# TensorE's item registers in the expert stage: sixteen values loaded at every fourth step in place of eight at every second

### What does this kernel compute?

```
x = layernorm(x + attention(x, W_qkv))              # x: 32 x 256 x 128, f32
scores = softmax(x @ gate_w.T)                      # 8 experts
top_scores, sel = top_k(scores, 2)
# each token through its two experts, 128 -> 256 -> 128
y = (silu(x_e @ w1[e]) * (x_e @ w3[e])) @ w2[e]
x = layernorm(x + sum of y * its score)
```

### What was edited?

TensorE's list of steps loads the entries of eight items (sixteen registers) at every fourth step, where it loaded those of four items (eight registers) at every second. The registers are picked by the step's number modulo 4 (`slot`) in place of modulo 2 (`half`). The lists of the other engines, VectorE's loads of its own table among them, stay as they are, and so do the matmuls, their waits and their order.

```
-            items = [pe.alloc_register(f"item{k}_{what}") for k in range(4) for what in ("expert", "column")]
+            items = [pe.alloc_register(f"item{k}_{what}") for k in range(8) for what in ("expert", "column")]
...
-                if m.half == 0 and m.valid(STEPS + 1):
+                if m.slot == 0 and m.valid(STEPS + 1):
...
-                        0:1, bass.ds(m.number * 4, 8)], [TOP_EXPERT, TOP_BLOCK] * 4)
+                        0:1, bass.ds(m.number * 4, 16)], [TOP_EXPERT, TOP_BLOCK] * 8)
...
-                        up(m, k, value[4 * m.half + 2 * k + 1])
+                        up(m, k, value[4 * m.slot + 2 * k + 1])
...
-                        down(m - 1, k, value[4 * m.half + 2 * k])
+                        down(m - 1, k, value[4 * m.slot + 2 * k])
```

More of the change, by code:

```diff
@@ L363, in attention_moe @@
         LAST2 = BLOCKS - 1 + DONE_LAG + 4
+        assert (STEPS // 4 * 4) * 2 + 8 <= ITEMS + 4
         def load_values(engine, registers, table, tops):
```

### What does the profiler show before the change?

How to read it: one execution, slowest core, us unless ns; L and a number is a source line. 1 busy time by engine, 2 the same in 40 slices (tenths; PEclk the granted TensorE clock), 3 DMA queues, 4 the chain that set the end, 5 groups by cost and what they waited for, 6 DMA issues and landing times.

```text
span 392.5 us, 10315 instructions
## 1 busy us (share of the span) xinstructions
PE 352.4 (90%) x2884; PEld 336.6 (86%) x2884; DVE 267.6 (68%) x1327; ACT 192.9 (49%) x658; POOL 238.7 (61%) x315
## 2 busy tenths in 40 slices
PE   6999999999998438999999998999999999999940
PEld 5899999999996428999999998898988999999930
DVE  3589999999999862554556665656566667676650
ACT  3777777777775113444545444444445444333310
POOL 2037577677676757772037777877877745546562
PEclk9999999999999557999999999999999999999995
DMA  2375222222221136776556666666666555665600
GB/s 74 98 217 148 71 79 78 76 75 84 73 70 39 50 90 199 240 247 218 194 199 230 223 231 204 216 220 210 213 220 212 208 212 215 222 222 215 217 28 20
DMA packets 41939, 62.39 MB, mean 159 GB/s; under 512 B 6168, under 2 KB 18848, under 8 KB 41888
## 3 DMA queue, kind: packets, MB, share of 16 engines
q1 hardware_dynamic: 35744, 48.45, 35.0%
q0 software_dynamic: 6144, 13.32, 12.2%
HBM read 12.10 MB, written 8.75 MB: 53 GB/s over the span
## 4 chain that ended last, share of the span: by engine, by line
PE 75%; POOL 8%; issue 7%; DVE 4%; ACT 3%; DMA 1%; DVEq 0%; POOLq 0%; ACTq 0%
PE bank L765 30%; PE bank L774 13%; PE bank L660 8%; PE bank L675 7%; POOL out_dram L491 4%; PE bank L650 4%; PE bank L668 4%; PE bank L644 4%; PE bank L639 2%; POOL rows_all L472 2%; PE bank L753 2%; POOL rows L452 1%; DMA rows_all<-rows,aim 1%; ACT rows_all L596 1%; ACT act L591 1%
## 5 line engine op out<-in xcount | busy, mean ns | idle before, releaser
L765 PE MATMUL bank<-xT_all,w_now 128*128 x1248 | 168.6, 279 | 6.4 <-DVE gated L1103 5.4
L765 PEld LDWEIGHTS bank<-xT_all,w_now 128*128 128x128 f32 x1248 | 153.6, 194 | 9.5 <-issue 9.4
L591 ACT ACTIVATE act<-bank 128x256 f32<-128x256 f32 x156 | 59.8, 383 | 128.4 <-PE bank L765 124.6
L1103 DVE TENSOR_TENSOR gated<-act,bank 128x256 f32<-128x256 f32 x156 | 64.7, 415 | 48.6 <-ACT act L591 47.2
L774 PE MATMUL bank<-w2s,gated 128*128 x624 | 95.2, 275 | 0.1
L452 POOL DMA_INDIRECT rows<-rows,place x64 | 63.4, 991 | 39.3 <-DVE rows L959 26.1
L774 PEld LDWEIGHTS bank<-w2s,gated 128*128 128x128 f32 x624 | 82.0, 192 | 0.3 <-issue 0.3
L491 POOL DMA_INDIRECT out_dram<-res,token x64 | 63.9, 998 | 28.0 <-DVE res L1130 13.6
L472 POOL DMA_INDIRECT rows_all<-rows,aim x64 | 62.4, 975 | 24.4 <-issue 14.4
L1112 DVE SCALAR_TENSOR_TENSOR rows_all<-bank,rows_all 128x128 f32 x156 | 53.9, 346 | 28.0 <-issue 27.1
L537 ACT ACTIVATE prob<-bank,nmax 128x256 f32<-128x256 f32 x64 | 29.7, 469 | 21.1 <-DVE nmax L845 21.1
(11 more groups left out here) (155 smaller groups left out, 475.7 us busy)
## 6 DMA issues: line engine op xcount, KB each, us to landing
w_now<-w SPq DMA_DIRECT2D x156, 256.0 KB
xv<-in_L_attn_x_dram SPq DMA_DIRECT2D x32, 128.0 KB, 2.3
w<-in_L_ffn_w_dram SPq DMA_DIRECT2D x2, 1024.0 KB
w2s<-in_L_ffn_w_dram SPq DMA_DIRECT2D x2, 512.0 KB
rows<-rows,place POOLq DMA_INDIRECT x64
rows_all<-rows,aim POOLq DMA_INDIRECT x64, 3.1
out_dram<-res,token POOLq DMA_INDIRECT x64, 2.6
w_in<-in_L_attn_W_qkv_dram SPq DMA_DIRECT2D x1, 192.0 KB
```

The costliest lines, as they stand in the source:

```text
L591: act.activation(act1[:, k], h_ps[k][:, 0:HC * P], ACT.Silu).then_inc(act_ready, 1)
L765: ins = pe.matmul(h_ps[k][:, c * P:(c + 1) * P], w_now[:, slot, c * P:(c + 1) * P], xT_flat[:, bass.ds(column, P)], start=True, stop=True)
L1103: ve.tensor_tensor(gated[:, 2 * m.half + k], act1[:, k], h_ps[k][:, HC * P:2 * HC * P], ALU.mult)\
```

### How long did it take before?

| what | value |
|---|---|
| measured, median of 3 runs (lowest to highest) | 395.0 us (393.6 to 396.15) |
| the profiled execution's own time | 394.22 us |
| span of its profile | 392.5 us |
| TensorE matmul, weight load | 352.4 us (90%), 336.6 us (86%) |
| VectorE, ScalarE, GpSimd | 267.6, 192.9, 238.7 us |
| chain that ended last | TensorE 75%, GpSimd 8%, issue 7%, VectorE 4% |
| line 765 weight loads, idle just before them | 9.5 us, 9.4 of it put down to issue |

### Did it help?

Change in run time: +2.4%.

The change made the kernel slower: 403.67 us median of 6 runs (402.72 to 405.85) against 394.88 us median of 6 runs of before, a ratio of 1.0236 with a 95% interval of 1.0213 to 1.0259. The profiled execution of after took 405.85 us, the slowest of its six, with a span of 404.1 us. So the two profiled spans differ by 11.6 us, 2.8 us more than the medians do (8.8 us).

What follows compares the result with a forecast made beforehand. The prediction took TensorE to bound the expert stage's first and last stretches and GpSimd its middle. Removing half of about 39 loads saved nothing in either, summing to 0 us: 394.8 us, range 391.5 to 398.5 us.

Steps and rivals of the forecast that it cites:

- Where TensorE limits the stage: First and last stretches of the expert stage: register loads cost nothing there, so removing half of them changes 0 us.
- the overlap: TensorE's outer stretches: register loads run while earlier matmuls still drain, leaving no idle time, so they cost nothing.
- The price of a load: Eight-register load, priced by VectorE's idle time of 0.78 us; sixteen might take twice that.
- The slow way that was named: TensorE-limited stretches: matmuls cover half of each longer load, some 11 gaps of 0.78 us, about 403 us; slower chance 0.13.
- The faster way: Middle: the load makes the gaps, nine of some 0.6 us halve, saving 3 to 5 us; chance of over 1% faster 0.12.
- The middle: About 229 to 310 us: 0.54 us TensorE gaps per 6.18 us come from GpSimd's pace, so fewer loads gain nothing.

### Why the prediction missed

The main cause: loading sixteen registers at once stops TensorE's instruction queue for longer than the matmuls queued before can hide. One load took 1456 ns at the median, against 722 ns for eight. In the stretches that TensorE limited before, a gap of 0.4 to 1.0 us opened at nearly every load, where there had been none or 0.15 us. The idle time ahead of the weight loads for the products with w1 and w3 rose from 9.5 to 19.9 us in the profiles, and the kernel's time from 394.9 to 403.7 us.

- **Where TensorE limits the stage: right of the kernel before, wrong of the change.** The prediction said that the register loads cost nothing there because queued matmuls cover them, so that fewer loads change nothing. The first half held: eight registers at every second step left no gap above 0.15 us from 155 to 217 us. The step that failed is the overlap: the sum took over "they cost nothing" for loads of twice the length and set this term at 0 us. The runs showed about 0.8 us for each of twelve loads in its place, and the kernel 8.8 us longer. With the sixteen registers kept and loaded eight at a time, the kernel took 395.35 us (before: 394.63). With two loads of eight back to back it took 406.62 us, and with sixteen at every second step 411.5 us. So it is the length of one stop that costs, neither the number of registers in use nor the spacing of the loads.
- **The price of a load could have been read before.** The prediction priced a load by a gap of 0.78 us in VectorE's row, and left open whether twice the registers take twice as long. The trace of before has the loads themselves: 299 ns median for SyncE's four registers and 722 ns for TensorE's eight. Twice 722 ns is some 1.4 us. The cover could be bounded too: from 182 to 206 us a load of 0.6 us and about as long again until the next weight load left no gap, so 1.2 us were covered. Whether twice that fits was the whole question, and it got a chance of 0.13.
- **The slow way that was named came true; that its size did is in part luck.** It had about 11 gaps of 0.78 us in the stretches that TensorE limits, and 403 us. The gaps were 0.74 us at 201 us and 0.49 us at 358 us, about 0.8 us in most places. But it took a load of 1.56 us of which queued matmuls cover 0.78 us, and had no restart after the load. At 201 us the load took 1.35 us, the restart after it 0.7 us, and queued work covered 1.3 us: the missing restart and the too short cover nearly cancel. It also left out the stage's first load, which has nothing to hide behind: the gap there rose from 1.32 to 2.99 us.
- **The faster way did not come, and its sum does not add up.** Nine gaps of some 0.6 us that halve are 2.7 us, not 3 to 5 us; the trace of before has thirteen gaps between 229 and 310 us.
- **The middle: right of the kernel before, not of the kernel after.** The prediction put the 0.54 us gaps from 229 to 310 us down to GpSimd's pace of 6.18 us per two steps, not to the load that stands at the same place. With twelve registers at every third step the gaps kept their 6.18 us, at places where no load was, and from 244 to 257 us each of them ended 0.12 to 0.13 us behind the VectorE multiply that TensorE waits for. So taking loads away there won nothing. That VectorE is late because of GpSimd rests on the chain and on GpSimd's busy time; no run made GpSimd faster. In the changed kernel four steps took 12.30 us against 12.37 us, but GpSimd did not keep that pace: it is out of the chain from 250 to 275 us, and the multiply that TensorE waits for had ended 1.5 us before the gap's end. The longer loads filled the room that GpSimd had left, so that in this stretch they cost nothing.

Part of the 11.6 us between the two profiled spans is not the loads'. A gap of 0.88 us at 174.23 us, 1.2 us before a load starts, is a wait for the item's expert weights: the last of the sixteen parts of their transfer landed at 174.05 us, 1.8 us behind the others. The kernel that loads its sixteen registers in halves has such a gap too (0.82 us at 182.39 us) and is not slower. And TensorE's clock rose later. From 140 to 150 us its matmuls were busy for only 2.55 us before and 2.11 us after, at a granted clock of 0.50 (1.2 GHz). From 150 to 155 us the granted clock was 0.72 before and 0.50 after; from 155 to 160 us it was 1.00 (2.4 GHz) before and 0.81 after. The stage's second and third items took 2.95 us of weight loads before and 3.54 us after:

```profile
150.55 2.95 PEld L765 LDWEIGHTS bank<-xT_all,w_now 128*128 128x128 f32 x16
...
152.61 3.54 PEld L767 LDWEIGHTS bank<-xT_all,w_now 128*128 128x128 f32 x16
```

Those 0.6 us need not be a cost of the change: with the registers loaded in halves, which was not slower, the same sixteen weight loads took 3.54 us too, at a granted clock of 0.54 from 150 to 155 us. Where the rest of the 2.8 us comes from by which the profiled spans differ more than the medians stays open. So does why one load of sixteen behind the stage's first took between 1.12 and 1.72 us at different places.

### What carries over to other kernels?

In this kernel a load of registers that hides behind queued work cost nothing until it and the restart after it were longer than that work: 722 ns at the median left no gap above 0.15 us where TensorE limits the stage, 923 ns cost 4.5 us over the kernel, 1456 ns 8.8 us. Batching such loads makes each longer and can turn a free cost into a visible one. Before batching, read the duration of the load in the instruction queue's own rows, add the restart after it, and compare with how long the engine's queued work lasts from the load's start. Where a gap stands beside an instruction, ask whether it keeps the rhythm of that instruction or of another engine. And where a pace stays the same after a change, look at what ends the wait: something else may set it now.

### What did the runs show of the hardware that was not expected?

The time of a load of registers from SBUF grew nearly in proportion to their number. The shortest ones took 295 ns for four (SyncE), 587 for eight, 847 for twelve and 1116 for sixteen (TensorE): (1116 - 295) / 12 is 68 ns a register. Two loads of eight back to back saved nothing over one of sixteen (406.62 against 403.67 us).

The Trainium skill, in "DMA: Bandwidth & Descriptors", section "Latency and other measured facts", gives `tensor_load` a floor of about 600 ns. Eight registers came near it (587 ns), but four, on SyncE, took 295 ns, so here the measurement decides: 600 ns is no floor.

From the start of a load to the running out of the queued weights it was about 1.3 us in two places (199.2 to 200.5 with sixteen registers, 175.2 to 176.47 with twelve). Near the stage's end it was 1.6 us (356.2 to 357.8), and there the gap was only 0.49 us. From the load's end to the next weight load another 0.7 us went by with sixteen registers, 0.6 us with twelve, and 0.4 to 0.5 us with sixteen of which eight were used.
